# Two sums evicted ahead of the distances of taps 3 and 4, and two dummy matmuls fewer, in an eight-core oriented-pooling and Fourier-mixer kernel

## The chip, the cores and the metric

The kernel runs on the 8 cores of one Trainium2 chip. Each core computes one image of the batch of 8, with the same program; nothing passes between the cores. The time is that of the slowest core in device microseconds, and the time of a kernel is the median over its runs.

## The reference, cut to what matters

Two layers follow each other on an image of 64 x 64 pixels and 16 channels. The first one finds an angle for each pixel (a 3x3 convolution to 8 channels, a relu, a 1x1 convolution, a sigmoid), samples the image bilinearly at 9 points along the angle and at 9 points across it, and forms a gate from the two sums:

```python
theta = np.pi * jax.nn.sigmoid(_conv(h, w1, b1))
tan_feat = _oriented_pool(x, cos_t, sin_t)       # sum over t = -4 .. 4 of samples at (y + t sin, x + t cos), over 9
nor_feat = _oriented_pool(x, -sin_t, cos_t)
r = jax.nn.relu(_conv(concatenate([tan_feat, nor_feat], -1), wr, br))
w = jax.nn.sigmoid(_conv(r, we, be))
x = (alpha_tan + alpha_norm) * x                 # the two halves of w
```

The second one is a layer norm, a linear map, a 2-D Fourier transform, a linear map with a gelu, the transform back, a residual, a second layer norm, a depthwise 3x3 convolution with a gelu, a linear map and a residual.

## The kernel before, in words

**Layout.** Partitions 0 to 63 (the lower half) hold the image rows for the tangent, partitions 64 to 127 (the upper half) those for the normal; the free axis holds 64 columns times 8 channels, 512 numbers, one PSUM bank. The image is first projected to the 8 channels of wr, so that the pooling runs on 8 channels.

**Pooling.** A sample at an integer offset (row a, column b) has a weight per pixel, a product of two hat functions of the distance to the sampled point. The four signs of an offset are taken together: `TILES` lists 19 pairs (a, b) with 0 <= a <= 4 and 1 <= b <= 4, and for each one TensorE forms a sum of shifted images (a "sum" below; the document calls sum number s S(s)). The list begins (0,1), (0,2), (1,1), (2,2), (2,1), (1,2), (0,3), (3,3). A sum takes two calls: `from_tangent(s)`, which reads the lower half, and `from_normal(s)`, which reads the upper half, adds to the same bank and waits until the first has ended (`tangent_ps`). They are called T(s) and N(s) here. The program order on TensorE is T(0), T(1), N(0), border_ends, T(2), N(1), T(3), N(2) and so on. T reads array rows 0 to 63 and N rows 64 to 127, so that T(s) and N(s-1) run side by side.

**What T(s) waits for.** First the neighbour sums and differences, made by GpSimd from the projected image (line 444 and lines 438 to 446): `next_added` for T(0), `far_added` for T(1), T(3) and later, `near_made` (VectorE, line 685) for T(2). Then the bank: `TURNED_BANKS` = [7, 4, 0, 5, 6, 7, 0, 5, 6, 7, ...]. Where a bank was used before, T(s) waits for the copy of the earlier sum to SBUF (`kept_sb`). T(6) takes bank 0 from S(2) and waits for `kept_sb` 3, T(7) takes bank 5 from S(3) and waits for `kept_sb` 4. T(3) also waits for `side_v_made` (VectorE, line 687), as bank 5 holds the ends of the border before.

**ScalarE** works in the order that is written out in lines 518 to 585: the projected image (line 534), three small evictions of the setup matmuls, then `far(n)` (line 553: the distance |tab - n| of tap n, written to PSUM) and `keep(s)` (line 557: the copy of S(s) out of its bank, for s below 12). Before, the order is far(1), far(2), keep(0), a wait for `hats_made` 1, far(3), far(4), keep(1), keep(2), ... keep(11). The distances of taps 1 and 3 share bank 3, hence the wait for `hats_made`.

**VectorE** makes the hats and the weights (lines 689 to 746): hat(1), hat(2), their signs and products, `own_w` (line 725, which waits for `kept_sb` 2, as it writes bank 4), a wait for `far_made` 4, hat(3), hat(4), the weights of taps 3 and 4. Then it multiplies each sum by its weight in the order `PRODUCTS` (line 767), and afterwards adds up the border (lines 771 to 779, `side_done`). TensorE adds the products in bank 0 (`folded`), 18 of them, then the ends of the border (after `side_done` 3), then the last two.

**Dummies.** `keep_clock(n)` issues n matmuls of 128x128 zeros into a bank that is free. `KEEP_TURN` of them stand between the projection and the setup matmuls (three small matmuls for the second layer), `KEEP_NEAR` of them behind the setup matmuls, in front of T(0):

```python
keep_clock(KEEP_TURN, bank[7])
...
mm(setup_ps[:, 192:192 + HID], K("b2").to_broadcast([C, P]), K("fe16")).then_inc(S("setup_ps"), 1)
...
keep_clock(KEEP_NEAR, bank[7])
pe.wait_ge(S("turn_loaded"), 16)
for s, (a, b) in enumerate(TILES):
```

**Behind the pooling** the gate, the layer norms, the Fourier transforms and the convolution follow each other, each one waiting for the one before.

Of the kernel before, what the change touches and what calls it, by code (L numbers as in the profile page):

```python
# [50 lines left out]
KEPT = 12  # L51
# [5 lines left out]

PIECES = [(6, 0, 8, 0), (7, 0, 4, 1), (4, 4, 4, 1)]
KEEP_Z = 5
KEEP_START, KEEP_TURN, KEEP_NEAR, KEEP_PART, KEEP_NORM = 10, 4, 1, (2, 1), ((8, 6, 8), (4, 2, 6))  # L60

CHANNEL_OF = [CH * h + 2 * q + c for q in range(4) for h in range(2) for c in range(2)]

# [183 lines left out]
def oriented_mixer(nc, win_in, img_in, zeros_in, edges_in, front_in, place_in, turn_in, late_in, masks_in, spec_in, out,  # L247
                   front_at, place_at, turn_at, late_at, masks_at, spec_at):
    with ExitStack() as ctx:
# [5 lines left out]
        def S(name):  # L255
            if name not in sems:
                sems[name] = ctx.enter_context(nc.semaphore(name))
            return sems[name]
# [260 lines left out]
        def _(act):  # L519
# [33 lines left out]
            def far(n):  # L553

                act.activation(far_ps[n], tab[:, :, n - 1:, :], ACT.Abs, bias=minus(n)).then_inc(S("far_made"), 1)

            def keep(s):

                act.wait_ge(S("turned_ps"), s + 1)
                copy(kept[:, s, :], turned_ps[s][:, :]).then_inc(S("kept_sb"), 1)  # L560
# [3 lines left out]
            def side_far(j0, j1):  # L564

                for j in range(j0, j1):
                    ins = act.activation(side_h[:, T + j, :], along, ACT.Abs, bias=minus(j))
                ins.then_inc(S("side_far"), 1)

            far(1)  # L570
            far(2)
            keep(0)
            act.wait_ge(S("hats_made"), 1)
            far(3)
            far(4)
            for s in range(1, KEPT):
                keep(s)
                if s == SIDE_FROM:
                    act.wait_ge(S("side_t_made"), 1)
                if s >= SIDE_FROM:  # L580
                    side_far(s - SIDE_FROM - T, s - SIDE_FROM - T + 1)
# [577 lines left out]
```

## Time and profile before

| | us |
|---|---|
| median of 3 runs (lowest and highest) | 90.73 (90.62 to 90.78) |
| the profiled execution, its own time | 90.93 |
| its span on the slowest core (core 2) | 89.1 |
| spans of all eight cores | 87.9 to 89.1 |
| TensorE busy (share of the span) | 81.7 (92%) |
| VectorE, ScalarE, GpSimd busy | 47.5, 37.4, 29.2 |

All times inside the execution are counted from the first instruction of core 2. A busy TensorE can be busy with dummies, and a matmul in fp32 leaves two records, one for each of its two passes; a record's length includes the way through the array, so that records overlap and the distance between starts tells the pace.

### The profile page before, as it was taken

To read this page: it belongs to the slowest core of one execution; us is meant where nothing else is said; L and a number is where in the kernel's file an instruction comes from. 1 tells how busy PE (TensorE), PEld (TensorE's weight loads), DVE (VectorE), ACT (ScalarE), POOL (GpSimd) and SP (SyncE) were. 2 spreads that over 40 slices of the span, in tenths; PEclk is the share of its full clock that TensorE was granted. 3 is DMA by queue.
4 is the path that set the end of the run, shared out by engine and by line. 5 is a ranking of instruction groups with operands and counts; after the bars stand their busy time and mean duration, and the time that the engine had idled before them with its cause. 6 is when DMAs were issued, how large, how long until landed. Compare 5 with 4: busy or idle time off the path is not lost.

```text
span 89.1 us, 2118 instructions; the slowest of 8 cores (87.9 to 89.1 us)
## 1 busy us (share of the span) xinstructions
PE 81.7 (92%) x882; PEld 55.4 (62%) x882; DVE 47.5 (53%) x120; ACT 37.4 (42%) x78; POOL 29.2 (33%) x52
## 2 busy tenths in 40 slices
PE   5998999999999999999997899879999999899950
PEld 5964975535545423336766799744999898845410
DVE  0000686999999999950118664640282864530320
ACT  4102238495899005010348362647432735523130
POOL 7400089979982989338302300000000000000000
PEclk9999999999999999999999999999999999999999
DMA  1989700220000000000000000000000000000022
GB/s 29 245 211 277 244 26 6 40 56 0 0 4 7 0 0 7 0 0 7 0 0 0 0 0 7 0 0 0 7 0 0 0 7 0 0 7 0 0 59 59
DMA packets 2286, 2.91 MB, mean 33 GB/s; under 512 B 1168, under 2 KB 1424, under 8 KB 2276
## 3 DMA queue, kind: packets, MB, share of 16 engines
q1 hardware_dynamic: 2132, 2.68, 11.9%
q8 instruction: 7, 0.11, 0.5%
q10 hardware_dynamic: 144, 0.09, 0.4%
q14 instruction: 3, 0.02, 0.1%
HBM read 2.49 MB, written 0.28 MB: 31 GB/s over the span
## 4 chain that ended last, share of the span: by engine, by line
PE 83%; DVE 8%; ACT 3%; issue 2%; ACTq 0%
PE bank L860 82%; DVE st L810 1%; DVE x L791 1%; DVE st L794 1%; PE bank L1055 1%; DVE kept L820 1%; ACT prod L604 1%; ACT prod L520 1%; ACT st L615 1%; ACT hid L528 1%; DVE st L816 1%; DVE st L817 1%; DVE st L818 1%; DVE st L813 1%; ACT prod L641 1%
## 5 line engine op out<-in xcount | busy, mean ns | idle before, releaser
L860 PE MATMUL bank<-clock_zeros 128*128 128x128 f32 x114 | 17.8, 310 | 1.0 <-DVE clock_zeros L653 1.0
L860 PEld LDWEIGHTS bank<-clock_zeros 128*128 128x128 f32 x114 | 15.7, 216 | 2.5 <-issue 1.2
L860 PE MATMUL bank<-near_diff,turn_c 64*64 64x512 f32 x60 | 16.6, 594 | 0.0
L860 PE MATMUL bank<-near_sum,turn_c 64*64 64x512 f32 x60 | 16.6, 594 | 0.0
L860 PEld LDWEIGHTS bank<-near_sum,turn_c 64*64 64x64 f32 x60 | 6.4, 132 | 6.5 <-issue 4.8
L860 PE MATMUL bank<-prod,place_c 128*64 128x512 f32 x40 | 9.2, 600 | 0.0
L767 DVE TENSOR_TENSOR prod<-kept,bank 128x512 f32<-128x512 f32 x12 | 7.8, 678 | 0.0
L520 ACT ACTIVATE prod<-bank 128x256 f32<-128x256 f32 (+1 forms) x10 | 4.3, 428 | 7.8 <-PE bank L860 6.9
L860 PE MATMUL bank<-near_sum,place_c 64*64 64x512 f32 x16 | 7.4, 602 | 0.1
L520 ACT ACTIVATE kept<-bank 128x512 f32<-128x512 f32 x12 | 6.8, 594 | 1.4 <-PE bank L860 1.4
L860 PE MATMUL bank<-projp,turn_c 64*64 64x512 f32 x16 | 7.3, 605 | 0.0
L860 PE MATMUL bank<-spec_c,prod 128*64 128x64 f32 (+1 forms) x224 | 7.1, 222 | 0.2 <-DVE prod L368 0.2
L860 PEld LDWEIGHTS bank<-spec_c,prod 128*64 128x64 f32 (+1 forms) x224 | 6.6, 129 | 0.4 <-ACT prod L520 0.3
L860 PEld LDWEIGHTS bank<-near_diff,turn_c 64*64 64x64 f32 x60 | 6.5, 132 | 0.0
L860 PE MATMUL bank<-zT,cw 112*128 112x256 f32 (+1 forms) x18 | 5.7, 459 | 0.1
L860 PEld LDWEIGHTS bank<-prod,place_c 128*64 128x64 f32 x40 | 2.6, 136 | 4.9 <-issue 4.0
L860 PEld LDWEIGHTS bank<-zT,cw 112*128 112x128 f32 x18 | 3.2, 189 | 2.6 <-issue 2.4
L379 DVE COPY prod<-bank 64x256 f32<-64x256 f32 x6 | 2.5, 420 | 4.3 <-PE bank L860 4.2
L860 PEld LDWEIGHTS bank<-late_w,prod 128*128 128x128 f32 x32 | 3.6, 192 | 0.8 <-ACT prod L626 0.8
L767 DVE TENSOR_TENSOR prod<-bank,weights 128x512 f32<-128x512 f32 x6 | 4.1, 682 | 0.0
L444 POOL TENSOR_TENSOR near_sum<-projp 128x512 f32<-128x512 f32 x1 | 1.3, 1262 | 8.3 <-ACT projp L520 8.3
L441 POOL TENSOR_TENSOR near_diff<-projp 128x512 f32<-128x512 f32 x3 | 3.8, 1275 | 0.0
(166 smaller groups left out, 134.3 us busy)
## 6 DMA issues: line engine op xcount, KB each, us to landing
late_w<-in_late SPq DMA_DIRECT2D x1, 720.0 KB, 6.9
spec_c<-in_spec SPq DMA_DIRECT2D x1, 416.0 KB, 6.7
win<-in_win SPq DMA_DIRECT2D x2, 198.0 KB, 3.4
turn_c<-in_turn SPq DMA_DIRECT2D x1, 256.0 KB, 5.5
img<-in_img SPq DMA_DIRECT2D x1, 256.0 KB, 6.2
out<-prod SPq DMA_DIRECT2D x2, 128.0 KB, 2.3
border<-border_scratch SPq DMA_DIRECT2D x2, 72.0 KB, 2.8
front_w<-in_front ACTq DMA_DIRECT2D x1, 89.0 KB, 3.5
```

The costliest lines, as they stand in the source:

```text
L379: return copy(dst, Z_ps[q][64 * kxh:64 * kxh + 64, :].rearrange("p (n r c i) -> p n r c i", n=8, r=2, i=2)[:, :, ri])
L441: pl.tensor_tensor(near_diff[:, n - 1, :], shifted(n), shifted(-n), ALU.subtract).then_inc(S("far_added"), 1)
L444: pl.tensor_tensor(near_sum[:, 0, :], shifted(1), shifted(-1), ALU.add).then_inc(S("next_added"), 1)
L520: copy = lambda dst, src, **kw: act.activation(dst, src, ACT.Copy, **kw)
L528: act.activation(hid[:, :, :].rearrange("p j y -> p (j y)"), conv_ps, ACT.Relu, bias=K("b3")).then_inc(S("hid_sb"), 1)
L604: act.activation(tg[:, 32 * h:32 * h + 32, :, :].rearrange("p x s c -> p (x s c)"), gate_ps[h][:, :], ACT.Tanh, scale=0.5).then_inc(S("tg_ ...
L615: act.activation(st[:, 4, :], st[:, 3, :], ACT.Abs_reciprocal_sqrt).then_inc(S(f"ln{i}_root"), 1)
L641: act.activation(yout[64:P, 256:512], f_late[64:P, 256:512], ACT.Identity, bias=K("b_fp")[64:P, :]).then_inc(S("y_sb1"), 1)
L767: v.tensor_tensor(pixels(prod[:, 1 + s, :]), pixels(turned), by_channel(weight), ALU.mult).then_inc(S("prod_made"), 1)
L791: v.scalar_tensor_tensor(out=x2[:, half, :], in0=sq[:, half, :], scalar=0.5, in1=img[:, half, :], op0=ALU.mult, op1=ALU.mult).then_inc(S(" ...
L794: ins = v.tensor_reduce(st[:, 0, half], x2[:, half, :], AX_X, ALU.add)
L860: mm = lambda o, l, rhs, start=True, stop=True: pe.matmul(o, l, rhs, start=start, stop=stop, skip_group_check=True)
```

## The change

ScalarE evicts S(1) and S(2) as well as S(0) before it waits for `hats_made` and computes the distances of taps 3 and 4. `KEEP_TURN` goes from 4 to 3, and `KEEP_NEAR` from 1 to 0.

```diff
-KEEP_START, KEEP_TURN, KEEP_NEAR, KEEP_PART, KEEP_NORM = 10, 4, 1, (2, 1), ((8, 6, 8), (4, 2, 6))
+KEEP_START, KEEP_TURN, KEEP_NEAR, KEEP_PART, KEEP_NORM = 10, 3, 0, (2, 1), ((8, 6, 8), (4, 2, 6))
...
             far(1)
             far(2)
-            keep(0)
+            for s in range(3):
+                keep(s)
             act.wait_ge(S("hats_made"), 1)
             far(3)
             far(4)
-            for s in range(1, KEPT):
+            for s in range(3, KEPT):
                 keep(s)
```

## Rows read from the trace of the kernel before

**Rows 1.** The page's granted clock in 40 slices of the span, in tenths.
```profile
PEclk9999999999999999999999999999999999999999
```

**Rows 2.** Chain that ended last, in order of time: start us, us, what.
```profile
19.25 0.06 issue
19.31 27.27 PE bank L860 x200
```

**Rows 3.** TensorE's timeline, 16.9 to 20.2 us: start us, us, instruction.
```profile
16.94 0.59 PE L860 MATMUL bank<-near_sum,turn_c 64*64 64x512 f32 x1
17.09 0.59 PE L860 MATMUL bank<-near_sum,turn_c 64*64 64x512 f32 x1
...
17.94 0.59 PE L860 MATMUL bank<-near_sum,turn_c 64*64 64x512 f32 x1
...
19.31 0.61 PE L860 MATMUL bank<-near_sum,place_c 64*64 64x512 f32 x1
...
20.19 0.59 PE L860 MATMUL bank<-near_sum,turn_c 64*64 64x512 f32 x1
```

**Rows 4.** ScalarE's timeline, 14.2 to 20.2 us, with the idle time before.
```profile
14.24 1.20 ACT L555 ACTIVATE bank<-tab,place_c 128x512 f32<-128x512 f32 x2 [0.27 <-DVE tab L683]
15.52 0.60 ACT L520 ACTIVATE kept<-bank 128x512 f32<-128x512 f32 x1
17.40 0.77 ACT L555 ACTIVATE bank<-tab,place_c 128x256 f32<-128x256 f32 x2 [1.28 <-DVE hats L695]
18.11 2.03 ACT L520 ACTIVATE kept<-bank 128x512 f32<-128x512 f32 x4
```

**Rows 5.** TensorE's timeline around the setup matmuls and the first sums, 10.7 to 15.4 us.
```profile
10.72 1.16 PE L860 MATMUL bank<-clock_zeros 128*128 128x128 f32 x8
11.81 1.10 PE L860 MATMUL bank<-late_w 64*128 64x64 f32 x6
12.83 0.49 PE L860 MATMUL bank<-clock_zeros 128*128 128x128 f32 x2
13.25 0.64 PE L860 MATMUL bank<-near_sum,place_c 64*64 64x512 f32 x1
...
14.16 0.59 PE L860 MATMUL bank<-near_sum,place_c 64*64 64x512 f32 x1
...
14.40 0.78 PE L860 MATMUL bank<-near_sum,place_c 64*64 64x512 f32 x2
...
15.02 0.46 PE L860 MATMUL bank<-place_c,turn 64*64 64x5 f32 x5
15.32 0.64 PE L860 MATMUL bank<-near_sum,turn_c 64*64 64x512 f32 x1
...
15.34 0.31 PE L860 MATMUL bank<-place_c,turn 64*64 64x5 f32 x3
```

**Rows 6.** The weight load of the second sum, from the timeline of all engines.
```profile
14.11 0.13 PEld L860 LDWEIGHTS bank<-near_sum,place_c 64*64 64x64 f32 x1 [0.66 <-POOL near_sum L440]
```

**Rows 7.** GpSimd's timeline: the first two neighbour sums.
```profile
11.57 1.26 POOL L444 TENSOR_TENSOR near_sum<-projp 128x512 f32<-128x512 f32 x1 [8.27 <-ACT projp L520]
12.79 1.26 POOL L440 TENSOR_TENSOR near_sum<-projp 128x512 f32<-128x512 f32 x1
```

**Rows 8.** VectorE's timeline, 15.6 to 18.9 us.
```profile
15.69 0.17 DVE L687 TENSOR_SCALAR side_v<-bank 128x10 f32<-128x10 f32 x1 [0.95 <-PE bank L860]
...
18.07 0.54 DVE L708 TENSOR_TENSOR few<-hats,bank 128x64 f32<-128x64 f32 x2
18.71 0.23 DVE L725 SCALAR_TENSOR_TENSOR bank<-bank,hat_own 128x64 f32<-128x64 f32 x1
18.86 0.61 DVE L695 TENSOR_SCALAR hats<-bank 128x256 f32<-128x256 f32 x2
```

**Rows 9.** VectorE's timeline: the last step of the border.
```profile
38.71 0.47 DVE L777 TENSOR_TENSOR ends<-side_r 64x40 f32<-64x40 f32 x2
```

**Rows 10.** TensorE's weight loads: the first load that uses the border's ends.
```profile
40.03 0.14 PEld L860 LDWEIGHTS bank<-place_c,ends 128*64 128x64 f32 x1 [0.29 <-issue]
```

## The prediction, made before the changed kernel was run

> **What bounds the kernel now.** I read the chain of waits first: from 19.31 us on it is TensorE for 27.27 us without a break, and just ahead of that it has a step of 0.06 us that is no work of TensorE [rows 2]. So the stage of the 19 sums and the folds behind it run at TensorE's pace, and what counts there is each pause between its sums. The page's clock line has a 9, nine tenths of full speed or more, in all 40 slices [rows 1], so no stage now runs at the lower of the two levels.
>
> Next TensorE's timeline around 19.31 [rows 3]. T(4) starts at 17.09 and T(5) at 17.94: a sum takes 0.85 to 0.86 us. T(6) should follow at 17.94 + 0.86 = 18.80; it starts at 19.31, so 0.51 us are lost. T(7) follows at 20.19, at the usual pace again. What T(6) waits for stands on ScalarE [rows 4]: four copies in one run from 18.11, lasting 2.03 us. One copy lasts 0.60 us [rows 4], so the starts are (2.03 - 0.60) / 3 = 0.48 apart, and keep(2) ends at 18.11 + 0.48 + 0.60 = 19.19, that is 0.12 us ahead of T(6). S(2) itself was complete when the second pass of N(2) had ended, at 16.94 + 0.59 = 17.53 [rows 3]. Copies 1 and 2 are late since ScalarE stands idle for 1.28 us until VectorE's hats are made and then computes far(3) and far(4) from 17.40 [rows 4]. The wait that ends last at T(6) is the eviction of S(2), and it is late by order, not for lack of time on ScalarE.
>
> Then the front [rows 5 to 7]. GpSimd ends the first neighbour sum at 11.57 + 1.26 = 12.83 and the second at 12.79 + 1.26 = 14.05 [rows 7]. The dummy behind the setup matmuls runs from 12.83 and T(0) starts at 13.25 [rows 5]; T(1)'s weights load at 14.11, released by the second neighbour sum after 0.66 us of waiting [rows 6].
>
> **The eviction order.** One copy, keep(0), stays where it was (15.52), and keep(1) and keep(2) move ahead of the wait for the hats. keep(2) can start some 0.05 us after 17.53, at 17.58, and ends at 18.18; with the 0.12 us seen above T(6) could start at 18.30, ahead of its turn at 18.80. The pause of 0.51 us is gone, and nothing else that T(6) waits for is near: its neighbour sum is two instructions behind the one that GpSimd ends at 14.05, and at 1.26 us each [rows 7] that is 16.57. This term is **-0.51 us**.
>
> What is queued behind the moved copies are far(3) and far(4). They start 0.48 us after keep(2), at 18.06, and take 0.77 [rows 4]: their end moves from 18.17 to 18.83. Two engines wait behind them. On ScalarE, keep(3) follows 0.71 us after the pair's start (as 18.11 follows 17.40), at 18.77, ends at 19.37 and lets T(7) go at 19.49. T(7) is due at 20.19 - 0.51 = 19.68, so 0.19 us are left. Even with no overlap between the instructions (17.58 + 0.60 + 0.77 + 0.60 + 0.12 = 19.67) it is in time. On VectorE, hat(3) starts at 18.86 before [rows 8]; ahead of it stands own_w at 18.71, which then waited for keep(1): VectorE was free at 18.07 + 0.54 = 18.61, and keep(1) ended at 18.71. After the change keep(1) is long done, own_w starts at 18.61, and hat(3) waits for far(4) until 18.83 + 0.05 = 18.88. So VectorE trades a wait for a copy for a wait for a distance, and its chain of weights and products moves by 0.02 us. I count **0** for it; the bounds are no move and the whole 18.83 - 18.17 = 0.66 us. What covers it: TensorE uses the border's ends from 40.03 [rows 10], and VectorE has them at 38.71 + 0.47 = 39.18 [rows 9]. That is 0.85 us of cover now, and about 0.30 once TensorE is 0.55 earlier. This cover is the next bound.
>
> **The dummies.** KEEP_TURN removes one dummy of four. The four have eight records in the 1.09 us from 10.72 to the setup matmuls at 11.81 [rows 5], so one is 0.27 us. But the setup matmuls are followed by a wait for GpSimd's first neighbour sum (12.83), and their results are evicted by ScalarE behind the angle, not earlier: **0**, and at most the same 0.27 as slack ahead of T(0). KEEP_NEAR removes the dummy from 12.83 to 13.25, so T(0) can start at about 12.93 (its neighbour sum plus 0.06 to 0.10) in place of 13.25. T(1) does not follow: its neighbour sum ends at 14.05 and it stays at 14.11 to 14.16 [rows 5, 6]. What moves is N(0). It starts at 14.40, which is 1.15 us after T(0), whose result it adds to; now it can start together with T(1), 0.23 us earlier. Whether T(2) gains from that is not shown by any row. T(2) stands behind the eight small records of border_ends (five from 15.02, three from 15.34), half of which use N's array rows. At best T(2) was held by N(0)'s second pass alone and moves by 0.23. At worst the eight records go one after another from 15.02 (T(1)'s two passes end there), five of them in 0.32 us, so 0.064 each and 0.51 for eight: T(2) at 15.53, 0.21 later than its 15.32. I take the four records of T's own array rows: 15.02 + 4 x 0.064 = 15.28, **-0.04 us**, as the first records do start at 15.02. T(3)'s wait for side_v (15.69 + 0.17 [rows 8]) is not near its 16.18.
>
> **Sum:** 0.51 + 0.04 = 0.55 us. From T(6) on each step is started by TensorE's own sequence or by something that follows it, up to the end of the chain. The profiled execution took 90.93 us (a span of 89.1 and 1.8 around it), 0.20 above the median of the runs; on its own time the sum gives 90.38, and on the median, by which the forecast is stated, 90.73 - 0.55 = **90.18 us**.
>
> **A rule against it.** The removed dummies are there for the clock. With them gone TensorE has no work for about 0.3 us ahead of T(0) (the setup matmuls' 12.83, or 12.56 with a dummy less, to 12.93), and again from 12.93 + 0.86 = 13.79 to 14.11. In the trace the pause of 0.51 us ahead of T(6) left the granted clock at full [rows 1], 2.4 GHz. The Trainium skill, TensorE: Matmul & The Clock Gate, section "Part 1: The HAM clock gate", says that the throttled state is the default and that activity releases it, so a TensorE with less to do can be put back to 1.2 GHz. By that rule the change could cost more than it gives (the fourth rival), and without it the sum stands at 0.55.
>
> **The rivals.**
> 1. *N(0) held T(2) alone.* For it: T(2) and the first late border record start within 0.02 us of each other (15.32 and 15.34), right where N(0)'s passes end. The gain is 0.51 + 0.23 = 0.74, the time 89.99 us. Against it: T(2) needs the four small records in any case.
> 2. *The border comes last.* If hat(3) moves by the whole 0.66 us, VectorE has the border's ends at 39.18 + 0.66 = 39.84, TensorE wants them at 40.03 - 0.55 = 39.48, waits 0.36, and the gain is 0.19: 90.54 us. Against it: the row of own_w shows VectorE waiting for keep(1) at just that place.
> 3. *The change does not do what it says:* T(6) waits for something that the views do not name, and stays at 19.31. Only the 0.04 of the front is left, and this is absorbed at T(6): 90.73 us. Against it: the 0.12 us between the end of keep(2) and T(6).
> 4. *Slower: the clock falls at the front.* The place is the stretch from the setup matmuls to T(1), with its two new pauses. Work at 1.2 GHz takes twice its time, so 0.55 us of the stage's work at that level already takes back the gain, and any more makes the kernel slower. If it lasted from T(1) at 14.16 to T(6)'s turn at 18.80, the cost is 4.64 us and the time 90.18 + 4.64 = 94.82 us. Against it: the pause at T(6) was longer than either new one and no slice shows a lower level [rows 1].
>
> **How the numbers follow.** The forecast (gain 0.30 to 0.74 by the bounds of the front, so 89.99 to 90.43) has a chance of 0.66, rival 1 has 0.14, rival 2 0.08, rival 3 0.07 and rival 4 0.05. A difference of 0.2% (0.18 us) is about what a measurement of this kernel can tell from no change. Rivals 1 and 2 are gains beyond that, so faster is 0.66 + 0.14 + 0.08 = 0.88; same is 0.07, slower 0.05. The range goes from 89.9 (rival 1 and the 0.08 us by which runs differ) to 90.5, which leaves out rivals 3 and 4 and the edge of rival 2.
>
> **What would show it.** Right: T(6) starts 0.86 us after T(5) and T(7) 0.86 after that; ScalarE shows three copies, then the two distances at about 18.0, then the rest; hat(3) on VectorE within 0.1 us of 18.86; T(1) still released by GpSimd at 14.11; the granted clock full in all slices. Wrong: a new pause ahead of T(7) (keep(3) behind the distances), a load of the border's ends that waits for VectorE, T(2) later than 15.32, or a slice with a lower clock.

## The result, and the profile after

The kernel became slower: the median of four runs is 92.68 us (92.60 to 92.83), beside 90.75 (90.62 to 90.85) for the kernel before on the same chip, a ratio of 1.022 (1.020 to 1.024). The forecast was 90.18 with a range up to 90.5, and it had given "slower" a chance of 0.05. The fourth rival came true: the clock falls at the front.

The page of the changed kernel, its first line and the granted clock (the same line as [rows 1]):

```profile
span 90.8 us, 2110 instructions; the slowest of 8 cores (87.5 to 90.8 us)
...
PEclk9999975579999999999999999999999999999999
```

Four slices that were at 9 in [rows 1] are at 7, 5, 5, 7: a stretch of the front ran at the lower of the two levels, 1.2 GHz. How long, and on which cores, is in the view of the cores (span, mean granted clock):

```profile
core 0: 90.5 us, clock 0.962
core 1: 87.5 us, clock 0.992
core 2: 90.7 us, clock 0.962
core 3: 90.8 us, clock 0.962
core 4: 89.8 us, clock 0.975
core 5: 89.4 us, clock 0.974
core 6: 89.4 us, clock 0.974
core 7: 87.7 us, clock 0.992
```

Six of eight cores fell, two did not (the 0.992 of cores 1 and 7 comes from the end of the span: on core 7 the granted clock is 0.50 from 87 us on, where TensorE has no work). The time is that of the slowest core, so cores 1 and 7 show what the change would have given and cores 0, 2 and 3 what it cost. Cores 3 and 7 can be laid over each other directly, since ScalarE starts its copy of the projected image at 10.18 us on both. Core 3 first, TensorE's timeline:

```profile
10.00 0.94 PE L861 MATMUL bank<-clock_zeros 128*128 128x128 f32 x6
10.87 1.10 PE L861 MATMUL bank<-late_w 64*128 64x64 f32 x6
12.26 0.91 PE L861 MATMUL bank<-near_sum,place_c 64*64 64x512 f32 x1 [0.30 <-POOL near_sum L444]
...
12.97 1.05 PE L861 MATMUL bank<-near_sum,place_c 64*64 64x512 f32 x1
...
21.05 0.59 PE L861 MATMUL bank<-near_sum,place_c 64*64 64x512 f32 x1
```

And core 7 of the same execution:

```profile
10.00 0.94 PE L861 MATMUL bank<-clock_zeros 128*128 128x128 f32 x6
10.87 1.10 PE L861 MATMUL bank<-late_w 64*128 64x64 f32 x6
12.26 0.61 PE L861 MATMUL bank<-near_sum,place_c 64*64 64x512 f32 x1 [0.30 <-POOL near_sum L444]
...
12.71 0.59 PE L861 MATMUL bank<-near_sum,place_c 64*64 64x512 f32 x1
...
13.39 0.64 PE L861 MATMUL bank<-near_sum,place_c 64*64 64x512 f32 x1
...
17.11 0.87 PE L861 MATMUL bank<-near_sum,turn_c 64*64 64x512 f32 x2
...
17.97 0.59 PE L861 MATMUL bank<-near_sum,place_c 64*64 64x512 f32 x1
```

From 7.78 us up to T(0) the two are equal row by row: three dummies, the setup matmuls, the pause of 0.30 us, T(0) at 12.26. Ahead of that they differ above all in the 20 records of the dummies at the start of the program (`KEEP_START`), on core 3 and then on core 7:

```profile
1.04 4.63 PE L861 MATMUL bank<-clock_zeros 128*128 128x128 f32 x20 [1.04 <-DVE clock_zeros L654]
...
1.04 4.10 PE L861 MATMUL bank<-clock_zeros 128*128 128x128 f32 x20 [1.04 <-DVE clock_zeros L654]
```

These records start 0.21 us apart to the last one on core 3, while on core 7 the last four starts are 0.11 apart: the clock came up later on core 3. The page's clock line shows 9 in these slices too, so it can't be read there. The section on the prediction comes back to this.

The second pass of T(0) starts 0.45 us after the first on core 7 and 0.71 after it on core 3; this second pass takes 0.59 on the one and 1.05 on the other. T(6), the last row of each, starts at 17.97 and at 21.05: **3.08 us** lost. The granted clock of core 3 in windows of one microsecond (the third number from the right; before it the engines' busy shares, first TensorE):

```profile
11.00:12.00 1.00, 0.96 (x6) 0.58 (x6) 0.90 (x4) 0.02 (x1) 1.00 (x1) 1.00 0.23 90
12.00:13.00 1.00, 0.74 (x3) 0.22 (x4) 0.85 (x4) 0.57 (x3) 1.00 (x2) 0.72 0.08 9
13.00:14.00 1.00, 1.00 (x6) 0.36 (x4) 1.00 (x2) 0.74 (x3) 1.00 (x2) 0.50 0.07 4
...
18.00:19.00 1.00, 1.00 (x9) 0.51 (x6) 1.00 (x5) 0.60 (x1) 0.80 (x4) 0.50 0.14 40
19.00:20.00 1.00, 1.00 (x12) 0.47 (x8) 0.26 (x2) 0.28 (x1) 0.78 (x3) 0.86 0.00 0
```

It is full until 12, at half from within 12 to 13 through 18 to 19, and comes back within 19 to 20. The whole loss is in that stretch. The chain that ended last says the same in its own way (start, us, what), beside [rows 2]:

```profile
12.13 0.14 issue
12.26 36.02 PE bank L861 x246
```

TensorE's unbroken run is now 36.02 us and begins at T(0). This chain has no pause ahead of T(6), or anywhere else behind T(0) up to 48.28 us: with the front at half speed, nothing that TensorE waits for is late.

On core 7 the planned effect can be read. T(6) starts 0.86 us after T(5) (17.11, the first of two near_sum records there, to 17.97). ScalarE's timeline, to be held against [rows 4]:

```profile
15.66 0.60 ACT L520 ACTIVATE kept<-bank 128x512 f32<-128x512 f32 x1 [0.43 <-PE bank L861]
16.75 0.60 ACT L520 ACTIVATE kept<-bank 128x512 f32<-128x512 f32 x1 [0.49 <-PE bank L861]
17.24 0.76 ACT L555 ACTIVATE bank<-tab,place_c 128x256 f32<-128x256 f32 x2
17.93 1.13 ACT L520 ACTIVATE kept<-bank 128x512 f32<-128x512 f32 x2
```

keep(1) and keep(2), each waiting only for its sum, then the two distances, then the rest.

**A measure for single cores.** The cores start their copy of the projected image at different times (9.37 to 10.96 us in the profiled executions). A core's span less the start of that copy is called its *rest* below; it doesn't depend on that start, and it tells effects of 0.1 us that the median can't. Kernel before, core 2: 89.1 - 10.89 = 78.2, and 78.18 to 78.31 over its eight cores. Changed kernel: 77.5 on cores 1 and 7 (a gain of 0.68), 79.0 on cores 4 to 6, 80.6 on cores 0, 2 and 3. A core counts as *fallen* when its mean granted clock is under 0.985. That was so in 32 of the 48 core executions of the changed kernel that were recorded, and in 17 of 416 of the kernel before; 12 of these 17 are in three executions in which a whole die ran at a lower clock, and the ratios leave such executions out.

### The profile page after: what moved, and what is told of

Its sections match the earlier page's. It is cut to its first block, busy times and chain, and to the rows that moved or that the text cites. A ratio compares the mean times of both kernels' runs of the same rounds, so it can differ in the third digit from the quotient of the medians.

```text
span 90.8 us, 2110 instructions; the slowest of 8 cores (87.5 to 90.8 us)
## 1 busy us (share of the span) xinstructions
PE 83.2 (92%) x878; PEld 55.9 (62%) x878; DVE 47.0 (52%) x120; ACT 37.6 (41%) x78; POOL 29.2 (32%) x52
## 4 chain that ended last, share of the span: by engine, by line
PE 81%; DVE 8%; ACT 4%; issue 2%; POOL 1%; ACTq 0%
PE bank L861 80%; POOL near_sum L444 1%; DVE st L811 1%; DVE x L792 1%; DVE st L795 1%; PE bank L1056 1%; DVE kept L821 1%; ACT prod L520 1%; ACT prod L605 1%; ACT projp L520 1%; ACT st L616 1%; ACT hid L528 1%; DVE st L819 1%; DVE st L817 1%; DVE st L818 1%
## 5 line engine op out<-in xcount | busy, mean ns | idle before, releaser
L861 PE MATMUL bank<-clock_zeros 128*128 128x128 f32 x110 | 17.1, 310 | 1.0 <-DVE clock_zeros L654 1.0
L861 PE MATMUL bank<-near_sum,turn_c 64*64 64x512 f32 x60 | 17.8, 635 | 0.0
L861 PE MATMUL bank<-near_diff,turn_c 64*64 64x512 f32 x60 | 17.8, 634 | 0.0
L861 PEld LDWEIGHTS bank<-clock_zeros 128*128 128x128 f32 x110 | 15.2, 217 | 2.4 <-issue 1.2
L861 PEld LDWEIGHTS bank<-near_sum,turn_c 64*64 64x64 f32 x60 | 7.0, 141 | 7.6 <-issue 5.5
L861 PE MATMUL bank<-near_sum,place_c 64*64 64x512 f32 x16 | 9.9, 819 | 0.3 <-POOL near_sum L444 0.3
L861 PE MATMUL bank<-projp,turn_c 64*64 64x512 f32 x16 | 9.7, 824 | 0.0
L861 PEld LDWEIGHTS bank<-near_diff,turn_c 64*64 64x64 f32 x60 | 7.0, 141 | 0.0
L440 POOL TENSOR_TENSOR near_sum<-projp 128x512 f32<-128x512 f32 x3 | 3.8, 1266 | 0.0
```

The source lines that it names most:

```text
L440: pl.tensor_tensor(near_sum[:, n - 1, :], shifted(n), shifted(-n), ALU.add).then_inc(S("far_added"), 1)
L861: mm = lambda o, l, rhs, start=True, stop=True: pe.matmul(o, l, rhs, start=start, stop=stop, skip_group_check=True)
```

## The experiments

The pair (KEEP_TURN, KEEP_NEAR) names a kernel's dummies: before (4,1), changed (3,0). Diffs are against the changed kernel. None of these kernels leaves out or changes any part of the computation; they move copies, dummies or one wait. The kernel before took 90.94, 90.96 and 90.95 us beside the three sets of runs.

**E1, the eviction order alone, with the dummies of before (4,1).**

```diff
-KEEP_START, KEEP_TURN, KEEP_NEAR, KEEP_PART, KEEP_NORM = 10, 3, 0, (2, 1), ((8, 6, 8), (4, 2, 6))
+KEEP_START, KEEP_TURN, KEEP_NEAR, KEEP_PART, KEEP_NORM = 10, 4, 1, (2, 1), ((8, 6, 8), (4, 2, 6))
```

> The new order on ScalarE, all five dummies back (4 in front of the setup matmuls, 1 behind). Theory (the loss is the clock that falls for want of dummies, the order is a gain of 0.51 us): 90.2 us, full clock on all eight cores, S(6) 0.86 us after S(5). Rival (the new order itself starves TensorE and brings the clock down): 92 us or more, with cores at a mean clock of 0.96 to 0.98. Rival (the gain is eaten behind the sums): 90.7 us at full clock.

90.34 us, ratio 0.992 (0.989 to 0.995); 1 of 80 core executions fallen, in a run of 94.05 us; rest 77.62 to 77.69. The order alone gives 78.25 - 77.65 = 0.6 us by the middles of the two ranges (the term was 0.51) and costs no clock. TensorE's and then ScalarE's timeline on core 3:

```profile
17.81 0.59 PE L861 MATMUL bank<-near_sum,turn_c 64*64 64x512 f32 x1
...
18.66 0.59 PE L861 MATMUL bank<-near_sum,place_c 64*64 64x512 f32 x1
...
19.52 0.59 PE L861 MATMUL bank<-near_sum,turn_c 64*64 64x512 f32 x1
```

```profile
17.45 0.60 ACT L520 ACTIVATE kept<-bank 128x512 f32<-128x512 f32 x1 [0.39 <-PE bank L861]
17.94 0.76 ACT L555 ACTIVATE bank<-tab,place_c 128x256 f32<-128x256 f32 x2
18.63 1.13 ACT L520 ACTIVATE kept<-bank 128x512 f32<-128x512 f32 x2
```

T(5), T(6) and T(7) follow at 0.85 and 0.86. So the loss of the change must come from the dummies.

**E2, the dummies alone (3,0), with the order of before.**

```diff
-            for s in range(3):
-                keep(s)
+            keep(0)
             act.wait_ge(S("hats_made"), 1)
             far(3)
             far(4)
-            for s in range(3, KEPT):
+            for s in range(1, KEPT):
                 keep(s)
```

> The old order on ScalarE, dummies as in the change (3 and 0). Theory (dummies alone bring the clock down): at least one core at a mean clock of about 0.96, and 92.7 us or a little more, as the pause of 0.51 us at S(6) is partly hidden where the clock is low. Rival (the order is needed for the fall): 90.5 to 90.8 us at full clock.

92.42 us, ratio 1.014 (1.008 to 1.020); 16 of 32 fallen, in all four runs. On cores that kept the clock the rest is 78.18 to 78.26, that of the kernel before: T(2) is earlier, and the pause at T(6) swallows it. The dummies alone make the kernel slower.

**E3 and E4, which of the two dummies.** (3,1) and (4,0), with the new order.

```diff
-KEEP_START, KEEP_TURN, KEEP_NEAR, KEEP_PART, KEEP_NORM = 10, 3, 0, (2, 1), ((8, 6, 8), (4, 2, 6))
+KEEP_START, KEEP_TURN, KEEP_NEAR, KEEP_PART, KEEP_NORM = 10, 3, 1, (2, 1), ((8, 6, 8), (4, 2, 6))
```

> The new order, one dummy fewer in front of the setup matmuls (3), the one behind them kept (1). Theory (the dummy behind the setup matmuls is the one that holds the clock): full clock on all cores, 90.2 us. Rival (the number of dummies in all counts): some cores at 0.96 to 0.98 and 91.5 to 92.8 us.

```diff
-KEEP_START, KEEP_TURN, KEEP_NEAR, KEEP_PART, KEEP_NORM = 10, 3, 0, (2, 1), ((8, 6, 8), (4, 2, 6))
+KEEP_START, KEEP_TURN, KEEP_NEAR, KEEP_PART, KEEP_NORM = 10, 4, 0, (2, 1), ((8, 6, 8), (4, 2, 6))
```

> The new order, four dummies in front of the setup matmuls, none behind. Theory (a dummy behind the setup matmuls holds the clock, as it fills the pause ahead of T(0)): cores at 0.96 to 0.98 and 92 to 92.8 us. Rival (the dummy in front counts as much, since with it the setup matmuls end just as the neighbour sum is ready): full clock and 90.0 to 90.2 us.

(3,1): 90.18, 90.19, 92.75 and 92.75 us in its four runs; 2 of 32 fallen, one core in each of the two long runs. One core is enough to make a run 2.6 us longer. (4,0): 90.27 us, ratio 0.991 (0.987 to 0.995), none of 56 fallen, rest 77.51 to 77.59. Removing KEEP_NEAR alone gives the front's gain and keeps the clock, so E4's theory missed and its rival held; with both removed the fall is the rule. Whether (3,1) falls more often than the kernel before (17 of 416) can't be told from 2 of 32. TensorE in (4,0) on core 1:

```profile
10.71 1.16 PE L861 MATMUL bank<-clock_zeros 128*128 128x128 f32 x8
11.80 1.10 PE L861 MATMUL bank<-late_w 64*128 64x64 f32 x6
12.97 0.61 PE L861 MATMUL bank<-near_sum,place_c 64*64 64x512 f32 x1
```

The fourth dummy pushes the setup matmuls back by 0.22 us (they start 0.91 after the projected image's copy began at 10.89, beside 10.87 - 10.18 = 0.69 in the changed kernel), and the pause ahead of T(0) shrinks from 0.30 to 12.97 - 12.90 = 0.07. So E4 differs from the changed kernel in two things, the amount of work and that pause.

**E7, the pause by itself.** (4,0), but T(0) also waits for VectorE's `turn`, which holds it up by 0.28 us.

```diff
+KEEP_START, KEEP_TURN, KEEP_NEAR, KEEP_PART, KEEP_NORM = 10, 4, 0, (2, 1), ((8, 6, 8), (4, 2, 6))
...
                     pe.wait_ge(S("next_added"), 1)
+                    if s == 0:
+                        pe.wait_ge(S("turn_made"), 1)
```

> The new order, 4 dummies and none behind, and T(0) also waits for the angle (turn_made), which ends some 0.28 us after the first neighbour sum: the pause ahead of T(0) is that of the changed kernel, about 0.3 us, with one dummy more in front of it. Theory (the pause brings the clock down): cores at 0.96 to 0.98, near 92.5 us. Rival (the number of dummies decides, the pause does not): full clock and 90.2 to 90.4 us.

93.04 us, ratio 1.023 (1.019 to 1.026); 5 of 32 fallen, one or two cores in each of the four runs. TensorE on core 4 (fallen), then on core 5:

```profile
12.77 0.90 PE L861 MATMUL bank<-near_sum,place_c 64*64 64x512 f32 x1 [0.35 <-DVE turn L677]
...
13.46 1.06 PE L861 MATMUL bank<-near_sum,place_c 64*64 64x512 f32 x1
```

```profile
13.01 0.61 PE L861 MATMUL bank<-near_sum,place_c 64*64 64x512 f32 x1 [0.36 <-DVE turn L677]
...
13.46 0.59 PE L861 MATMUL bank<-near_sum,place_c 64*64 64x512 f32 x1
```

The pause alone brings falls back, but far fewer than the changed kernel has (5 of 32 beside 32 of 48). It is a part of the cause, not all of it, and neither E7's theory nor its rival held whole.

**E8 and E11, less work in front without that pause.** (2,1) and (2,2): the dummies behind the setup matmuls fill the pause ahead of T(0), in (2,1) all but 0.10 us of it (on core 6, which kept the clock, the dummy's records end at 11.80 and T(0) starts at 11.90; the expectation below put this pause at 0.3).

```diff
-KEEP_START, KEEP_TURN, KEEP_NEAR, KEEP_PART, KEEP_NORM = 10, 3, 0, (2, 1), ((8, 6, 8), (4, 2, 6))
+KEEP_START, KEEP_TURN, KEEP_NEAR, KEEP_PART, KEEP_NORM = 10, 2, 1, (2, 1), ((8, 6, 8), (4, 2, 6))
```

> The new order, 2 dummies in front of the setup matmuls and 1 behind: three dummies as in the changed kernel, and the same pause of 0.3 us ahead of T(0), but one of them stands behind the setup matmuls. Theory (place behind the setup matmuls matters): full clock and 90.2 us. Rival (only the number and the pause matter): cores at 0.96 to 0.98 in most executions, near 92.6 us.

```diff
-KEEP_START, KEEP_TURN, KEEP_NEAR, KEEP_PART, KEEP_NORM = 10, 3, 0, (2, 1), ((8, 6, 8), (4, 2, 6))
+KEEP_START, KEEP_TURN, KEEP_NEAR, KEEP_PART, KEEP_NORM = 10, 2, 2, (2, 1), ((8, 6, 8), (4, 2, 6))
```

> The new order, 2 dummies in front of the setup matmuls and 2 behind: four in all. Theory (four dummies in all hold the clock, wherever they stand, if no pause is left): full clock in nearly all executions; T(0) 0.2 us later than with two and one, 77.6 us behind the copy of the projected image, 90.3 us. Rival (what counts is the work in front of the setup matmuls): cores at 0.96 to 0.98 in most executions, near 92.7 us.

(2,1): 93.57 us, ratio 1.029 (1.022 to 1.035), 30 of 32 fallen. (2,2): 92.76 us beside 90.95 for the kernel before, 8 of 32 fallen, at least one core in each of four runs. Both theories, that dummies behind the setup matmuls hold the clock, missed. (2,2) has as many dummies as (4,0) and no pause ahead of T(0), and it falls more often (8 of 32 beside 5 of 152 over E4 and E10). (3,1) has as many too; its 2 of 32 are too few to rank it. What happened on its core 4:

```profile
10.55 1.10 PE L861 MATMUL bank<-late_w 64*128 64x64 f32 x6
11.58 1.19 PE L861 MATMUL bank<-clock_zeros 128*128 128x128 f32 x4
12.70 1.11 PE L861 MATMUL bank<-near_sum,place_c 64*64 64x512 f32 x1
```

and on its core 5, which kept the clock:

```profile
10.94 1.10 PE L861 MATMUL bank<-late_w 64*128 64x64 f32 x6
11.96 0.71 PE L861 MATMUL bank<-clock_zeros 128*128 128x128 f32 x4
```

On core 4 the dummies behind the setup matmuls themselves run at half speed (1.19 us in place of 0.71). The clock falls as they start. In fine windows of the granted clock the fall begins 1.3 to 1.7 us after the start of the projected image's copy on this core and on four of the seven fallen cores of the profiled (2,1), which is ahead of T(0); in the changed kernel it begins 1.9 to 2.9 us after that start. A dummy that stands behind the fall is no remedy, and this is a likely reason for the place in front of the setup matmuls to count more.

**E6 and E9, the pause ahead of T(1).** A dummy between T(0) and T(1), in bank 0, which S(2) uses later; with (3,0), the changed kernel's own, and with (4,0).

```diff
                 if s:
                     from_normal(s - 1)
+                if s == 0:
+                    keep_clock(1, bank[0])
```

> The changed kernel (3 dummies in front of the setup matmuls, none behind) with one dummy more between T(0) and T(1), which fills the second pause and leaves the first one, of 0.3 us ahead of T(0). Theory (the pause ahead of T(0) brings the clock down): cores at 0.96 to 0.98 in most executions and a median near 92.5 us. Rival (the amount of work in the whole stretch decides): full clock in most executions, 90.2 us.

> The new order, 4 dummies in front of the setup matmuls, none behind, one between T(0) and T(1): five dummies as before the change, and no pause in the stretch. Theory (the dummy between fits into T(0)'s wait for the second neighbour sum and costs nothing): full clock in every execution, 77.5 us from the copy of the projected image to the end, 90.2 us. Rival (the dummy delays T(1) or N(0)): 77.7 us and 90.4 us.

(3,0) with it: 93.6 us beside 90.96 for the kernel before, 35 of 48 fallen, no fewer than without. So filling the pause ahead of T(1) does not keep the clock. (4,0) with it: 90.53 us, ratio 0.996 (0.993 to 0.999), 3 of 96 fallen, rest 77.79 to 77.90, that is 0.3 worse than (4,0) and more than E9's rival had expected. TensorE on its core 5:

```profile
14.00 0.49 PE L861 MATMUL bank<-clock_zeros 128*128 128x128 f32 x2
14.42 0.64 PE L861 MATMUL bank<-near_sum,place_c 64*64 64x512 f32 x1
```

T(1) has to follow the dummy and starts at 14.42, 3.51 us after the projected image's copy began at 10.91, in place of 3.21; this 0.30 goes through to the end.

**E5, E10 and E12, one dummy more, and two kernels again.** (5,0); then (4,0) and the changed kernel (3,0) once more beside it.

```diff
-KEEP_START, KEEP_TURN, KEEP_NEAR, KEEP_PART, KEEP_NORM = 10, 3, 0, (2, 1), ((8, 6, 8), (4, 2, 6))
+KEEP_START, KEEP_TURN, KEEP_NEAR, KEEP_PART, KEEP_NORM = 10, 5, 0, (2, 1), ((8, 6, 8), (4, 2, 6))
```

> The new order, 5 dummies in front of the setup matmuls, none behind: as many as before the change, all in front. Theory (the fifth dummy moves the setup matmuls past the first neighbour sum, so T(0) starts later, N(0) with it, and T(2) loses what it had gained): 77.6 to 77.65 us from the copy of the projected image to the end, full clock, 90.3 us. Rival (T(0) has room, so the dummy is free): 77.53 us, 90.2 us.

> The kernel of the run with 4 dummies in front and none behind once more, with more executions and beside its neighbours on one chip. Theory (four dummies and no pause ahead of T(0) are enough for the clock): no core below 0.985 beyond what the kernel before shows, 90.2 us, 0.992 of the time before. Rival (the first run was lucky): cores at 0.96 to 0.98 in several executions.

> The changed kernel once more, beside the others on one chip. Theory (three dummies and the pause): more than half of the cores at 0.96 to 0.98, at least one in every execution, 92.6 us. Rival (the fall belongs to the chip of the first run): full clock in most executions, 90.1 us.

| kernel | us | ratio to before | fallen core executions |
|---|---|---|---|
| (5,0) | 90.20 | 0.991 (0.989 to 0.993) | 0 of 48 |
| (4,0) | 90.24 | 0.992 (0.990 to 0.995) | 5 of 96, in 2 of 12 runs |
| (3,0), the changed kernel | 92.69 | 1.019 (1.016 to 1.022) | 36 of 48, in 6 of 6 runs |

The fifth dummy costs nothing (rest 77.50 to 77.60): it moves T(0) from 2.08 to 2.16 us after the copy's start, but T(1), which waits for the second neighbour sum, starts at 3.22 beside 3.21. In E4 and E10 together 5 of 152 are fallen, four of them in one run of 98.95 us; that is no more than in the kernel before. (4,0) and (5,0) with the new order are faster than the kernel before, by 0.8 to 0.9%, and than the changed one; their intervals don't tell them apart.

## Why the prediction was wrong, point by point

- **The bound and the pause at T(6): right.** T(6) follows T(5) by 0.86 wherever the clock held, and E1 gives 0.6 us by the rest for a term of 0.51. One reading beside it was too broad: [rows 1] doesn't show that no stage ran at the lower level, since the start dummies of the kernel before also take 4.63 us on core 2, at the pace of core 3 above.
- **What is queued behind the copies: right.** Counted from the start of the projected image's copy (10.89 before, 10.76 in E1), the distances were forecast at 18.06 - 10.89 = 7.17 and start at 17.94 - 10.76 = 7.18; keep(3) at 7.88, and it starts at 7.87; T(7) loses nothing. VectorE's hat(3) was to move by 0.02 and stands at 7.97 in both.
- **The border's cover: mis-sized, without effect.** It was put at 0.30 us. On core 7 of the changed kernel VectorE has the ends at 37.51 + 0.47 = 37.98 and TensorE's load of them starts at 38.65, so 0.67 is left: VectorE's products follow the earlier sums, and the border moved along.
- **The front: mis-sized, between its bounds.** T(2) was to gain 0.04. Its first pass gains 0.22 (4.43 to 4.21 us after the copy's start), the whole of what the first rival gave N(0), but its near_sum record follows only at 4.32, and T(5) starts 0.12 earlier (7.05 to 6.93). The rest agrees: 77.65 in E1, 77.55 in E4. With the order that makes 0.7 us where the clock holds, beside the 0.55 of the sum.
- **The dummies: this step failed.** KEEP_TURN was costed at 0 because TensorE waits for GpSimd's first neighbour sum behind the setup matmuls, and ScalarE evicts their results later. As time that was true: at full clock no term is missing. What the dummy also did, keeping the clock full through the setup matmuls, was left to the fourth rival and given 0.05, with the argument that the 0.51 us of pause ahead of T(6) [rows 3] had left the clock full. That said little about the front: E2, the dummies alone, makes the kernel slower (1.014), with 16 of 32 cores fallen. The pause at T(6) lies between sums that fill the array back to back; the one ahead of T(0) lies behind six small records. And the length of that pause does not decide by itself: cores 3 and 7 have the same 0.30, E11 falls without any, E7 falls in 5 of 32 with 0.35. The rule weighed in the prediction, that the throttled state is the default and activity releases it (the Trainium skill, TensorE: Matmul & The Clock Gate, section "Part 1: The HAM clock gate"), pointed to the right side, and the 0.50 granted on core 3 from 13 us on agrees with it.
- **The price of the fall.** The fourth rival named the place (the setup matmuls to T(1)), and the falls begin there. It said that 0.55 us of work at the low level takes the gain back; a fallen core loses 3.08 us, or 1.45 where the clock is back by about 17 (rest 79.0 beside 77.55). The 4.64 us were too many: they let all the work from T(1) to T(6) run at 1.2 GHz, which would have taken 9.28 us, while the low stretch of core 3, by the windows 0.56 + 6 + 0.28 us, is 6.84. Half of that is 3.42, and the pause of 0.27 ahead of T(1) on core 7 (13.39 - 12.26 - 0.86) is filled on core 3, so about 3.15 are left, close to the 3.08. What the rival did not see is that each core falls or not by itself, and that the slowest of eight sets the time: at 32 of 48, no execution escaped, and even 2 of 32 spoiled two of four.

What stays open: why cores with equal rows from 7.78 us on part, and how (3,1) and (2,2) would rank over more runs; each had four. To the first the traces have a hint, the length of the 20 start dummies. In the profiled executions of the four runs with (3,0) (the changed kernel, E12, E2, E6) it sorts all 32 cores: the 19 that fell took 4.40 to 4.64 us for them, the 13 that kept the clock 3.84 to 4.37. In (4,0) (E4 and E10) 14 cores took 4.42 to 4.64 and none of those fell, so (4,0) did not keep its clock by a luckier start. In (2,1) cores at 3.90 to 4.30 fell as well. No run set this start on purpose, so that it decides is not shown.

## What to carry to other kernels

A dummy that costs no time is not thereby free to remove: ask which stretch it stands in front of and how thin the work there is, and test it alone, with the number of cores that fall as the measure, since with eight cores one is enough to lose the run. A pause that the clock survived in dense work says nothing about a shorter one behind small matmuls. Where a change has a part that moves work and a part that thins it out, put them on the chip one by one: here the first gave 0.6 us, and the second cost 1.45 to 3.08 us on each core that fell in the profiled execution.

## What the runs showed of the hardware

The clock can fall while the profile shows TensorE fully busy. Core 2 of E8, windows of one microsecond (TensorE's busy share first, the granted clock third from the right):

```profile
10.00:11.00 1.00, 1.00 (x8) 0.68 (x7) 0.90 (x5) 0.71 (x2) 0.42 (x1) 1.00 0.82 289
11.00:12.00 1.00, 1.00 (x6) 0.69 (x4) 0.90 (x4) 0.00 (x0) 1.00 (x2) 0.77 0.28 83
12.00:13.00 1.00, 1.00 (x5) 0.29 (x4) 0.88 (x3) 0.83 (x4) 1.00 (x1) 0.50 0.03 5
```

Here TensorE ran two dummies, the setup matmuls and one more dummy, one behind the other, and the busy share stayed at 1.00 while the grant went from 1.00 to 0.50. A few small matmuls count as busy on the page for the whole of their way through the array, so the busy share of a thin stretch doesn't show that the clock is safe. And the fall is not the same on all cores: with the same program two cores of one execution ran on at 2.4 GHz and six fell to 1.2, and cores 3 and 7 among them had the same rows from 7.78 us up to T(0).
